# Products with V of two blocks of 128 source tokens made together in the attention rounds

**Trace summary.** How to read it: one execution, slowest core, us unless ns; L and a number is a source line. 1 busy time by engine, 2 the same in 40 slices (tenths; PEclk the granted TensorE clock), 3 DMA queues, 4 the chain that set the end, 5 groups by cost and what they waited for, 6 DMA issues and landing times.

```text
span 972.5 us, 12645 instructions
## 1 busy us (share of the span) xinstructions
PE 917.9 (94%) x4133; PEld 541.3 (56%) x4133; DVE 631.6 (65%) x1281; ACT 417.2 (43%) x789; POOL 107.1 (11%) x108
## 2 busy tenths in 40 slices
PE   7898899999999989999899999999999998999988
PEld 3746545445766545554775744544676754554545
DVE  4757788883744598883671678887383468887221
ACT  2110356674321347666212236667331135777420
POOL 6221000000421000000411100000032100000000
PEclk8999999999999999999999999999999999999999
DMA  8201488702200379721120068850220047870020
GB/s 277 59 1 22 75 108 106 108 3 87 87 0 1 78 102 121 86 55 54 37 87 1 25 104 110 105 96 3 87 87 0 1 90 101 117 89 1 2 87 22
DMA packets 43248, 65.21 MB, mean 67 GB/s; under 512 B 9734, under 2 KB 29100, under 8 KB 42924
## 3 DMA queue, kind: packets, MB, share of 16 engines
q1 hardware_dynamic: 41576, 63.81, 36.8%
q10 hardware_dynamic: 1412, 0.53, 0.2%
q0 software_dynamic: 192, 0.01, 0.0%
HBM read 25.99 MB, written 2.10 MB: 29 GB/s over the span
## 4 chain that ended last, share of the span: by engine, by line
PE 70%; DVE 11%; DMA 6%; issue 5%; ACT 4%; SPq 3%; DVEq 0%; POOL 0%; ACTq 0%
PE PS L1083 32%; PE PS L1311 11%; PE PS L1271 10%; PE PS L1287 9%; DVE neg_max L965 4%; DMA QS<-max_rows 3%; PE PS L1383 3%; SPq L436 2%; ACT PROB L716 1%; DMA WO<-in_L_xattn_wo 1%; PE PS L1364 1%; DMA KS<-k_parts 1%; PE PS L1131 1%; PE PS L1372 1%; DVE y_den L886 1%
## 5 line engine op out<-in xcount | busy, mean ns | idle before, releaser
L965 DVE TENSOR_REDUCE neg_max<-PS 128x1 f32<-128x512 f32 x512 | 321.2, 680 | 48.8 <-PE PS L1271 46.4
L716 ACT ACTIVATE PROB<-PS 128x512 f32<-128x512 f32 x512 | 272.1, 600 | 111.7 <-PE PS L1287 110.7
L1271 PE MATMUL PS<-KS,QS 96*128 96x512 f32 x384 | 175.4, 472 | 7.6 <-DMA KS<-k_parts 3.9
L1287 PE MATMUL PS<-QS,KS 98*128 98x512 f32 x384 | 151.8, 402 | 0.8 <-ACT PROB L716 0.8
L1311 PE MATMUL PS<-PROB,V 128*17 128x512 f32 x1024 | 133.8, 598 | 5.7 <-DMA QS<-max_rows 5.0
L1271 PEld LDWEIGHTS PS<-KS,QS 96*128 96x128 f32 x384 | 71.8, 188 | 104.7 <-DVE neg_max L965 79.8
L521 POOL TENSOR_TENSOR rstd<-var_eps,minus_half 128x2 f32<-128x2 f32 (+1 forms) x40 | 32.2, 804 | 670.7 <-DVE var_eps L796 670.7
L1287 PEld LDWEIGHTS PS<-QS,KS 98*128 98x128 f32 x384 | 72.2, 190 | 18.1 <-ACT PROB L716 8.9
L611 ACT ACTIVATE geluT<-PS 128x512 f32<-128x512 f32 x32 | 19.1, 597 | 107.2 <-PE PS L1083 107.2
L1083 PE MATMUL PS<-actT,W 128*128 128x512 f32 x128 | 57.7, 610 | 1.1 <-ACT actT L648 1.1
L1083 PE MATMUL PS<-W,hT 128*128 128x256 f32 x256 | 56.0, 379 | 0.9 <-DVE hT L908 0.9
(11 more groups left out here) (166 smaller groups left out, 1204.9 us busy)
## 6 DMA issues: line engine op xcount, KB each, us to landing
W<-in_L_xattn_w SPq DMA_DIRECT2D x8, 1024.0 KB, 7.6
QS<-q_parts SPq DMA_DIRECT2D x64, 128.0 KB, 4.6
KS<-k_parts SPq DMA_DIRECT2D x64, 128.0 KB, 4.9
QS<-q_parts SPq DMA_DIRECT2D x64, 64.0 KB, 2.3
KS<-k_parts SPq DMA_DIRECT2D x64, 64.0 KB, 2.3
QS_lent<-q_parts SPq DMA_DIRECT2D x32, 128.0 KB, 4.8
KS_lent<-k_parts SPq DMA_DIRECT2D x32, 128.0 KB, 4.9
x_in<-in_x SPq DMA_DIRECT2D x4, 512.0 KB, 3.5
```

Source lines behind the costliest of these rows:

```text
L716: act.activation(PROB[:, blk % 2, s % NJ, half, :], PS[:, SCORE_BANK + u % SCORE_BANKS, :], ACT.Exp, scale=KD ** -0.5).then_inc(exped.sem, 1)
L965: nc.vector.tensor_reduce(neg_max[:, g % 2, c:c + 1], PS[:, n % MAX_BANKS, :], AX.X, ALU.max, negate=True).then_inc(max_red.sem, 1)
L1271: pe.matmul(PS[:, n % MAX_BANKS, :], QS[slot][0:ROW_MAX, j, t * P:(t + 1) * P], KS[slot][0:ROW_MAX, j, :], start=True, stop=True).then_inc ...
L1287: pe.matmul(PS[:, SCORE_BANK + u % SCORE_BANKS, :], KS[slot][0:ROWS, j, st * P:(st + 1) * P], QS[slot][0:ROWS, j, :], start=True, stop=Tru ...
```

**Starting point.**

- median of 3 runs: 975.52 us (972.21 to 976.02)
- profiled execution, its own time: 974.23 us
- span of the profiled execution: 972.5 us
- PE busy: 917.9 us (94%)
- DVE busy: 631.6 us (65%)
- ACT busy: 417.2 us (43%)
- share of the chain that ended last: L1311, L1271, L1287: 11%, 10%, 9%
- DVE reductions L965 in that chain: 4%
- passes of L1311 (products with V): number, busy, mean of one: 1024, 133.8 us, 598 ns
- exponentials L716: number, busy, mean of one: 512, 272.1 us, 600 ns

**Reference program.**

```python
q = jnp.einsum('btd,mdhk->mbhtk', n1, mha_wq) + mha_bq[:, None, :, None, :]
kk = jnp.einsum('btd,mdhk->mbhtk', n1, mha_wk) + mha_bk[:, None, :, None, :]
v = jnp.einsum('btd,mdhk->mbhtk', n1, mha_wv) + mha_bv[:, None, :, None, :]
scores = jnp.einsum('mbhtk,mbhsk->mbhts', q, kk) / jnp.sqrt(jnp.float32(KD))
attn = jax.nn.softmax(scores, axis=-1)
ctx = jnp.einsum('mbhts,mbhsk->mbthk', attn, v)
```

**Modification.**

`value_product(blk, half)`, called ahead of every second step for one tile of 128 source tokens, becomes `value_products(blk)`, called ahead of every fourth step (where the step's number leaves 2 when divided by 4) for both tiles. The first tile of a block is made at the step where it was made before, the second two steps earlier than before. The products, their number and their order of adding stay.

```diff
-                def value_product(blk, half):
+                def value_products(blk):
                     if not 0 <= blk < 2 * HT:
                         return
-                    st = 2 * (blk % 2) + half
-                    if half == 0:
-                        pe.wait_ge(exped.sem, exped.at(b, 2 * NJ * (blk + 1)))
-                        if blk == 0:
-                            pe.wait_ge(v_ones.sem, v_ones.at(b, 1))
-                        if blk % 2 == 0 and blk >= 2:
-                            pe.wait_ge(c_copied.sem, c_copied.at(b, blk // 2))
-                    for j in range(NJ):
-                        a = pe.matmul(PS[QUAD * j:QUAD * j + KD + 1, 6, :], V[:, st, HT * j + blk // 2, :],
-                                      PROB[:, blk % 2, j, half, :], start=(st == 0), stop=(st == NT - 1))
-                    if half == 1:
-                        a.then_inc(pv_done.sem, 1)
+                    pe.wait_ge(exped.sem, exped.at(b, 2 * NJ * (blk + 1)))
+                    if blk == 0:
+                        pe.wait_ge(v_ones.sem, v_ones.at(b, 1))
+                    if blk % 2 == 0 and blk >= 2:
+                        pe.wait_ge(c_copied.sem, c_copied.at(b, blk // 2))
+                    for half in range(2):
+                        st = 2 * (blk % 2) + half
+                        for j in range(NJ):
+                            a = pe.matmul(PS[QUAD * j:QUAD * j + KD + 1, 6, :], V[:, st, HT * j + blk // 2, :],
+                                          PROB[:, blk % 2, j, half, :], start=(st == 0), stop=(st == NT - 1))
+                    a.then_inc(pv_done.sem, 1)
...
-                    if s >= 2 and s % 2 == 0:
-                        value_product((s - 2) // NJ - 1, (s - 2) % NJ // 2)
+                    if s % NJ == 2:
+                        value_products(s // NJ - 1)
```

**Estimate beforehand.** DVE, nearly full, was to run dry behind merged groups and hold up PE: +17 us beside the maxima, 5 us off in row tails, sum +12 to +13, so 988 us, 8 in 10 between 971 and 1000.

**Outcome.** Run time went up by 0.72%.

The kernel after takes 980.93 us (median of 10 runs, 977.68 to 983.7); before took 972.72 us in the 10 runs beside them. The ratio is 1.0072, with a 95% interval of 1.0053 to 1.0091: slower by 7 us. Ratios and intervals are of fast executions alone (one of 5021 us, of the kernel merged only while the maxima run, is left out), and a change in us is the ratio applied to the time of before, which need not be the difference of the medians (8.2 us here). The profiled execution took 981.27 us, its span is 979.5 us.

The account below looks back on a forecast made before the run.

Parts of the forecast that it names:

- the way in and out: PE entering and leaving a V group: about 0.3 us, paid once per block when merged; 64 blocks, 20 us if PE bounds.
- DVE runs dry behind each merged group: A merged group keeps PE away about 2.2 us, reductions start 0.54 us later: more than three banks of DVE work.
- a block then lasts 6.67 us: Beside the maxima: eighth maximum product waits until 4.25 us, then score and group; before some 6.3; 11 blocks, +17 us.
- Full banks: Three maximum banks: the eighth maximum product may start only after the fifth reduction and the splitting or division, at 4.25 us.
- the tails of the rows gain 5 us: Last blocks of a row, without maxima: the 0.3 us saving may stand, 4 x 4 x 0.3 = 5 us off.
- ACT should not bind: ACT, at about 0.5 us an exponential, was not expected to limit the kernel.

**Why the prediction missed its size.**

The forecast was 988 us, slower by 12 to 13. The main cause of the measured slowdown (ratio 1.0072, 7 us) is that at two places a double group of products with V, which keeps PE from all other work for about 2 us, makes PE wait afterwards for what another engine could not make in that time: for DVE's splitting of the row maxima behind the odd blocks (their group stands at step 2 of the eight steps of a round, just ahead of the splitting), and for ACT's last exponentials at the end of a batch row. At the third place, the even blocks (step 6 of a round), it gains. With only the odd blocks among 0 to 11 merged the kernel was 7.7 us slower (1.0079), with only the blocks 12 to 15 merged 5.0 us slower (1.0052), and with only the even blocks among 0 to 11 merged 7.7 us faster (0.9921). The sum of the three is 5.0 us, against 7.0 measured for the whole. It counts one gain twice: PE's wait for the row maxima on their way by DMA fell by 4.1 us with the even blocks merged, by 2.7 with the odd ones, and by 4.6 with both, so about 2.2 us have to be added, an estimate from one trace each (in three kernels that leave the blocks 0 to 11 alone the wait was 5.7 to 6.8 us).

The waits themselves are in the traces: PE waited 12.8 us for the split maxima in the kernel after, 32 times, against 4.7 us, 8 times, before, and 3.8 us, 4 times, for the last exponentials, against none. Each of the two losses came and went with its blocks; no run moved the splitting or the last exponentials themselves.

Point by point:

- Forecast: merging saves the way in and out once a block, about 0.3 us. Right by the starts: a merged group measured 0.32 us from the last score and 1.84 us to the next product, as worked out (0.33 and 1.85), which with one ordinary start of 0.24 is 2.40 us, against 2.62 for two single groups; another 0.1 us lies in the next start behind a group. Of this the busy time of the products with V shows half: 133.8 us before and 123.9 after, 0.15 us a block. The Trainium skill, TensorEngine Tiling (Array Packing), Key Properties, says that a change of tiling mode drains TensorE. The trace agrees as far as starts on either side of a group are 0.33 and 0.34 us apart, where score products follow each other at 0.24; that it is a drain no run here shows, since they are 0.34 us apart also behind a product that had waited for its bank (425.87 and 426.21 us in the kernel after).
- Forecast: DVE runs dry behind each merged group. Right: idle 0.80 and 1.11 us in one round of the kernel after. But it had been idle before, 0.49 and 0.81 us behind two single groups of that round, and its waits for maximum products grew in all only from 46.4 to 53.0 us.
- Forecast: a block then lasts 6.67 us, by the splitting or by the division, which both stand behind the fourth reduction, so each block made beside the maxima costs 0.4 us, 17 us in all. This is the step that failed. It holds for the odd blocks alone (6.61 us against 6.23, 24 of them in the kernel, 9 us), and there PE was held above all by its turn of the split maxima, which starts 0.68 us behind the score ahead of it, where it started 0.24 us behind before (426.32 to 426.56). Full banks, the wait that the forecast put its whole loss on, took only about 0.1 us at the sixth product and less at the eighth. They come close behind, though: the fifth reduction ended 0.1 us before the eighth product started, so that without the turn the bank would by estimate have held PE for most of that time. Behind the even blocks comes the division, and the trace has it behind the sixth reduction, not the fourth; there the bank of the eighth product cost about 0.1 us of the 0.3 saved, and the block gained 0.15 us (6.35 against 6.5). The average of 6.3 us for a block before hid that the two halves of a round differ.
- A gain was left out: PE had waited 5.7 us for the row maxima on their way by DMA, which it needs at the first step of each round. The second half of an even block's products used to stand behind that wait; merged, these 0.86 us of work stand ahead of it, and it fell to 0.6 us with the change and to 1.6 us with the even blocks alone merged. These 4.1 us, with 24 times 0.15 to 0.18 us, come to about 8 us, near the 7.7 us that the even blocks bring.
- Forecast: the tails of the rows gain 5 us, and ACT should not bind. Wrong in sign: they lost 5.0 us. PE waits 1.0 us in each row for the last exponentials (3.8 us in all), since the work that had filled that time, the second group of the last block but one, is now done before (read from the traces; no run tests it alone); and in the last row the clock fell to 1.2 GHz for 3.4 us, 1.6 us lost on one group. That three banks for the scores were the limit was tried and does not hold: with six PSUM banks for the scores of the last row, in both kernels, the merged tail was still 1.4 us behind, against 1.7 with three (clock left out).

The two errors, +13 us too much beside the maxima (17 forecast, 3.7 measured with the tails left as before) and 10 us too little in the tails (5 off forecast, 5.0 on measured), partly cancel, so that +12 us was forecast and 7 to 8 measured. That the forecast came as near as it did is luck: the sign beside the maxima was right, both sizes were not. Left open is part of the 3.7 us beside the maxima: the four rows of that kernel's trace account for 2.2 us, 1.0 of them in the tails, where PE waits 0.35, 0.41 and 0.40 us in the first three rows for a DVE result (L829) that it transposes for the next row and had not waited for at that place before. Between its second and third row a second stretch at half clock is seen, which may be chance, since such stretches come and go between executions.

**What to carry to other kernels.**

Before merging two bursts of work on the engine that bounds, list for each place what the other engines owe it within the next burst's length, in program order: the same edit made the kernel 7.7 us faster at one place of a round and 7.7 us slower at the other. An idle feeder engine is no loss by itself (DVE ran dry 1.38 us and the block still got shorter); ask which ordered wait its lateness reaches. At the end of a loop, keep some of the bounding engine's own work for the time in which the last inputs are made, and forecast the steady part and the tail apart.

**What the runs showed of the hardware.**

TensorE's clock fell to half for 3.4 us in the middle of attention, with PE still busy 1.78 and 1.52 of the 2 us windows before; passes of the group in it started 0.86 us apart by fours, where they start 0.43 us apart at full clock. It fell at the same place in the kernel with the merged tails alone, and in no profiled execution of the kernels whose last tail had single groups (before, also with six banks, and those with only blocks 0 to 11, or the even or odd ones of them, merged). Merged groups do not bring it every time: in the execution with six banks for the scores the merged last tail ran at full clock. Nor do all executions of the kernel after seem alike: the four with a mean granted clock of 0.993 took 977.7 to 979.0 us, the six with 0.990 or 0.991 took 980.6 to 983.7; where their clock fell is on record for one of them only.
